# Two of sixteen tiles of a gather taken over by one-hot matmuls instead of one, in a message-passing kernel

## The chip, the cores and the metric

The kernel runs on 1 core of one Trainium2 chip. The metric is the device time of one execution in microseconds. Three runs of the kernel before took 1068.8, 1072.3 and 1074.16 us; the median is 1072.3 us.

## The reference

A graph has 3125 nodes with 128 features and 53125 edges, sorted by their destination. The nodes are normalised and clipped, then two message steps follow, each of which reads the node rows of both ends of every edge, runs a small two-layer network on them and sums the results by destination.

```python
h = jnp.maximum(_layernorm(x, axis=-1), 0.0)
for _ in range(MESSAGE_STEPS):                      # 2
    h_i = h[ei]                                     # ei = src, random
    h_j = h[ej]                                     # ej = dst, sorted
    edge_input = jnp.concatenate([h_i, h_j, edge_attr], axis=-1)
    m_ij = jax.nn.relu(edge_input @ We1 + be1) @ We2 + be2
    m = jax.ops.segment_sum(m_ij, ej, num_segments=N)
    h = h + m
out = x + h + bias
```

## The kernel before

The first layer is linear, so its two node parts are multiplied once per node: the tables P = h W_src and Q = h W_dst stand in HBM, one pair per step. An edge then needs row src of P, row dst of Q and its 32 edge features. Edges are padded to 53248 and cut into 104 groups of 512, each of four tiles of 128 edges. A step is a loop of 26 iterations with four groups (u = 0 to 3) in each; most buffers have four slots, one per u. Lines named here are those of the profile.

What happens to a group:

- GpSimd (POOL) issues one indirect DMA per tile (L331), which gathers 128 rows of P from HBM into `gath`. It starts a group when VectorE has read the slot's last contents, that is, four groups earlier.
- SyncE loads the indices (`src_idx`), the destinations repeated on 64 partitions (`dst_rows`), the edge features (into `lhs`) and 64 rows of Q from the group's first destination (into `rhs`).
- VectorE (DVE) builds one-hot columns of the destinations in `lhs` (`build_picks`, L790) and one-hot rows for the later sum (`onehot`, L798).
- TensorE (PE) multiplies `lhs` by `rhs` into PSUM bank u (`pre_activation`, L546, four fp32 matmuls that the trace shows as eight), which gives Q row, edge part and bias.
- VectorE adds the gathered rows (`add_gathered`, L812, result in `act_in`); ScalarE (ACT) clips at zero (L423).
- TensorE sums the messages of the group into 64 destination nodes (`sum_messages`, L569, and in step 0 the degree counts, L575), two groups later; VectorE adds them to `msgT` (and to `deg_one` in step 0) three groups later (`add_messages`, L824 and L826).

Of the sixteen tiles of an iteration POOL gathers fifteen. The last tile of group 3 (`PE_GROUP`) is fetched by TensorE. P lies in SBUF as a sum of three bf16 parts (`p_parts`, 25 node tiles of 128 nodes by 384 columns). VectorE compares the 128 source numbers of the tile (`src_rows16`) with the node numbers (`build_src_onehot`, L772), which gives 25 one-hot blocks of 128x128 in `src_onehot`, and TensorE accumulates 25 matmuls of 128x384 (`fetch_rows`, L556) in PSUM bank 7. The 25 node tiles are spread over the four groups by `FETCH`: 6, 6, 6 and 7. VectorE then adds the three parts and writes the rows into `gath` (`join_rows`, L779). The source numbers come by a DMA from SyncE, repeated on all partitions, and ScalarE turns them into int16 (`narrow_src_row`, L460).

Each engine runs its own program in the order in which it is written, and they meet in semaphores. In an iteration TensorE does, for u = 0 to 3, the pre-activation of group u, its part of the fetch, and the sum of two groups earlier. Ahead of group 3's it starts the node update of a tile (`update_tiles`, L586 and L587), which waits for VectorE's `msgT`, and at the end of the iteration it finishes it (`finish_tiles`, L597, in step 1 L601 and L602), which waits for `h_tile`, the last work of VectorE's iteration (`update_h`, L838). VectorE does, for each u, the picks of group u+1, the one-hot rows of u, for u = 3 in step 0 the split of P's new rows (L754 to L758) and in both steps `join_rows`, then `add_gathered` of u-1, the source one-hots for the next part of the fetch, and `add_messages` of u-3. Nothing on VectorE passes a waiting instruction.

Of the kernel before, what the change touches and what calls it, by code (L numbers as in the profile page):

```python
# [9 lines left out]
P = 128  # L32
# [3 lines left out]
TILES = 4  # L36
# [7 lines left out]
PE_GROUP = U - 1  # L44
FETCH = [(u * NODE_TILES // U, (u + 1) * NODE_TILES // U) for u in range(U)]
# [14 lines left out]
def gnn_kernel(nc, x, src_groups, dst_groups, dst_row, src_row, group_base, edge_t, we1, be1, we2, be2, bias,  # L60
# [11 lines left out]
    with ctx:  # L72
# [47 lines left out]
        src_rows = sb("src_rows", [P, P], i32)  # L120
        src_rows16 = sb("src_rows16", [P, P], i16)
# [83 lines left out]
        by_dma = [TILES - (u == PE_GROUP) for u in range(U)]  # L205
# [16 lines left out]
        def _(sp):  # L222
# [34 lines left out]
            def load_src_row(s, i, first):  # L257
                if not first:
                    sp.wait_ge(src16_ready, s * ITERS + i)
                end = (PE_GROUP + 1) * EDGE_GROUP  # L260
                sp.dma_start(src_rows[:, :], src_row[bass.ds(i, 1), end - P:end].to_broadcast([P, P])
                             ).then_inc(srcrow_in, 16)
# [101 lines left out]
        def _(act):  # L364
# [89 lines left out]
            def narrow_src_row(s, i, first):  # L454

                turn = s * ITERS + i
                act.wait_ge(srcrow_in, 16 * (turn + 1))
                if not first:
                    act.wait_ge(src_onehot_ready, U * turn)
                nc.scalar.activation(src_rows16[:, :], src_rows[:, :], ACT.Copy).then_inc(src16_ready, 1)  # L460
# [37 lines left out]
        def _(pe):  # L498
# [51 lines left out]
            def fetch_rows(s, i, u, first):  # L550

                pe.wait_ge(src_onehot_ready, U * (s * ITERS + i) + u + 1)
                if u == 0 and not first:
                    pe.wait_ge(rows_joined, s * ITERS + i)
                for t in range(*FETCH[u]):
                    last = nc.tensor.matmul(fetched, src_onehot[:, t, :],  # L556
                                            p_parts[s][:, t, :, :].rearrange("p k c -> p (k c)"),
                                            start=(t == 0), stop=(t == NODE_TILES - 1))
                last.then_inc(rows_fetched, 1)
# [47 lines left out]
            def windowed_iteration(s, i, first, tile, first_tile=False):  # L607
                for u in range(U):
# [4 lines left out]
                    if not (first and s > 0):  # L613
                        fetch_rows(s, i, u, first)
# [34 lines left out]
            for s in range(STEPS):  # L649
                with pe.If(flag == 0):  # L650
                    pe.wait_ge(parts_ready, len(BATCHES) + s * TURNS)
                    if s > 0:
                        for u in range(U):
                            fetch_rows(s, 0, u, False)
# [23 lines left out]
        def _(dve):  # L678
# [88 lines left out]
            def build_src_onehot(s, i, u):  # L767

                if u == 0:
                    dve.wait_ge(src16_ready, s * ITERS + i + 1)  # L770
                t0, t1 = FETCH[u]
                nc.vector.tensor_tensor(src_onehot[:, t0:t1, :],  # L772
                                        src_rows16[:, :].unsqueeze(1).to_broadcast([P, t1 - t0, P]),
                                        node_ids[:, t0:t1, :], ALU.is_equal).then_inc(src_onehot_ready, 1)

            def join_rows(s, i):

                dve.wait_ge(rows_fetched, U * (s * ITERS + i + 1))
# [64 lines left out]
            def windowed_iteration(s, i, first, tile, first_tile=False, last=False):  # L843
                for u in range(U):
# [12 lines left out]
                    if u < U - 1 and not (first and s > 0):  # L857
                        build_src_onehot(s, i, u + 1)
                    if u == U - 1 and not last:
                        build_src_onehot(s, i + 1, 0)  # L860
# [57 lines left out]
            for s in range(STEPS):  # L918
                with dve.If(flag == 0):
# [7 lines left out]
                    for u in range(1 if s == 0 else U):  # L927
                        build_src_onehot(s, 0, u)
# [64 lines left out]
```

## Time and profile before

| | |
|---|---|
| median of three runs | 1072.3 us |
| profiled execution, from its first to its last instruction | 1070.9 us (no other time of it is recorded) |
| PE busy, mean granted clock | 872.1 us (81%), 0.844 |
| POOL busy | 782.7 us (73%), 780 gathers |
| DVE busy | 539.4 us (50%) |
| ACT busy | 185.7 us (17%) |
| fetch matmuls L556 | 1300, 314.3 us busy |
| source one-hots L772 | 208, 117.5 us busy |
| joins L779 | 52, 29.0 us busy, 164.8 us of waiting for PE |

The span is the time between the first and the last instruction. Busy time is counted per engine, and since the ends of matmuls are modelled a busy PE need not be at its peak. The granted clock is that of TensorE: 1.00 is 2.4 GHz and 0.50 is 1.2 GHz; 0.844 is a mean over stretches at the one and at the other.

### The profile page before, as it was taken

The numbers are of one execution on the slowest core, as the hardware profiler recorded it, in microseconds if no ns is written. First come the engines' busy times: TensorE is split into PE (matmuls) and PEld (weight loads), VectorE is DVE, ScalarE is ACT, GpSimd is POOL, SyncE is SP. The second block draws the span as 40 slices with busy tenths as digits, with TensorE's granted clock in tenths as the row PEclk, the third lists the DMA queues.
The fourth block names the chain that finished last, engine by engine and source line by source line (L and its number), as shares of the span: only waits on it lengthen the run. The fifth ranks groups of instructions, "written<-read, shape, count | busy, mean of one in ns | idle before, by whom it ended". The sixth has DMA issues, their size and how long they took to land.

```text
span 1070.9 us, 22741 instructions
## 1 busy us (share of the span) xinstructions
PE 872.1 (81%) x5513; PEld 700.3 (65%) x5513; DVE 539.4 (50%) x1453; ACT 185.7 (17%) x375; POOL 782.7 (73%) x795
## 2 busy tenths in 40 slices
PE   4687898897888979889767778788887978878887
PEld 4566676675666767667636566576766767667665
DVE  7754465555555556555533444443544445445443
ACT  4311111111111111112111111111111111111111
POOL 4577777777777777777727777777777777777774
PEclk9897788789988987989868888887887887888788
DMA  4634444444444444344414444343444434444441
GB/s 132 164 106 108 102 109 110 109 110 110 108 109 104 114 103 112 106 106 112 108 54 100 105 104 108 102 112 97 109 107 105 108 102 105 106 107 105 105 104 49
DMA packets 127283, 113.41 MB, mean 106 GB/s; under 512 B 54998, under 2 KB 94812, under 8 KB 127260
## 3 DMA queue, kind: packets, MB, share of 16 engines
q1 hardware_dynamic: 88236, 55.41, 20.5%
q0 software_dynamic: 24960, 51.17, 18.5%
q10 hardware_dynamic: 14064, 6.56, 2.2%
q8 instruction: 10, 0.16, 0.1%
q14 instruction: 13, 0.11, 0.0%
HBM read 104.83 MB, written 8.19 MB: 106 GB/s over the span
## 4 chain that ended last, share of the span: by engine, by line
PE 32%; DMA 26%; issue 18%; POOL 13%; DVE 5%; DVEq 3%; SPq 2%; POOLq 1%; ACT 0%
DMA gath<-p_tab,src_idx 16%; POOL gath L331 13%; PE bank L546 11%; PE bank L556 10%; DMA src_idx<-src_groups 9%; PE bank L569 5%; DVEq L817 2%; PE bank L586 1%; PE bank L587 1%; DVE gath L779 1%; DVE act_in L812 1%; PE bank L601 1%; DVE h_tile L838 1%; DVE msgT L826 1%; PE bank L508 1%
## 5 line engine op out<-in xcount | busy, mean ns | idle before, releaser
L331 POOL DMA_INDIRECT gath<-p_tab,src_idx x780 | 770.9, 988 | 275.6 <-issue 208.9
L556 PE MATMUL bank<-p_parts,src_onehot 128*128 128x384 bf16 x1300 | 314.3, 391 | 25.4 <-DVE src_onehot L772 22.0
L812 DVE TENSOR_TENSOR act_in<-bank,gath 128x512 f32<-128x512 f32 x208 | 143.4, 689 | 298.8 <-DMA gath<-p_tab,src_idx 125.6
L546 PE MATMUL bank<-rhs,lhs 97*128 97x128 f32 x1664 | 276.1, 317 | 10.5 <-DMA rhs<-q_tab 9.5
L423 ACT ACTIVATE act_in<-act_in 128x512 f32<-128x512 f32 x208 | 130.8, 629 | 765.7 <-DVE act_in L812 762.9
L569 PEld LDWEIGHTS bank<-onehot,act_in 128*128 128x128 f32 x1664 | 248.8, 218 | 22.0 <-issue 10.1
L546 PEld LDWEIGHTS bank<-rhs,lhs 97*128 97x128 f32 x1664 | 237.1, 219 | 32.4 <-issue 15.2
L569 PE MATMUL bank<-onehot,act_in 128*128 128x64 f32 x1664 | 236.5, 292 | 2.2 <-DVE onehot L798 1.8
L556 PEld LDWEIGHTS bank<-p_parts,src_onehot 128*128 128x128 bf16 x1300 | 146.9, 115 | 125.2 <-issue 51.3
L772 DVE TENSOR_TENSOR src_onehot<-src_rows,node_ids 128x768 bf16<-128x768 int16 x208 | 117.5, 566 | 0.0
L779 DVE TENSOR_REDUCE gath<-bank 128x128 f32<-128x384 f32 x52 | 29.0, 558 | 168.7 <-PE bank L556 164.8
L790 DVE TENSOR_SCALAR lhs<-dst_rows,window_node 64x512 f32<-64x512 int32 x208 | 101.0, 486 | 24.3 <-issue 21.3
L586 PE MATMUL bank<-msgT,w 128*128 (+2 forms) x96 | 27.0, 367 | 84.3 <-DVE msgT L826 80.0
L798 DVE TENSOR_TENSOR onehot<-rel,iota_nodes 128x256 f32<-128x256 f32 x208 | 84.8, 408 | 0.0
L586 PEld LDWEIGHTS bank<-msgT,w 128*128 128x128 f32 x96 | 16.1, 211 | 90.3 <-issue 83.1
L826 DVE TENSOR_TENSOR msgT<-msgT,bank 128x64 f32 x208 | 43.3, 208 | 2.7 <-PE bank L569 2.3
L601 PE MATMUL bank<-ident,h_tile 128*128 128x128 f32 x50 | 13.9, 365 | 34.4 <-DVE h_tile L838 34.4
L597 PE MATMUL bank<-w1sd,h_tile 128*128 128x256 f32 x50 | 19.2, 473 | 25.6 <-DVE h_tile L838 25.6
L601 PEld LDWEIGHTS bank<-ident,h_tile 128*128 128x128 f32 x50 | 8.5, 214 | 38.2 <-DVE h_tile L838 38.2
L575 PE MATMUL bank<-onehot,ones 128*1 128x64 bf16 x416 | 29.2, 192 | 0.0
L587 PE MATMUL bank<-deg_one,tail_rows 1*128 (+5 forms) x96 | 28.9, 388 | 0.0
L597 PEld LDWEIGHTS bank<-w1sd,h_tile 128*128 128x128 f32 x50 | 8.4, 208 | 29.7 <-DVE h_tile L838 29.5
(58 smaller groups left out, 265.7 us busy)
## 6 DMA issues: line engine op xcount, KB each, us to landing
dst_rows<-dst_row SPq DMA_DIRECT2D x208, 128.0 KB
lhs<-edge_t SPq DMA_DIRECT2D x208, 64.0 KB
gath<-p_tab,src_idx POOLq DMA_INDIRECT x780
rhs<-q_tab SPq DMA_DIRECT2D x208, 32.0 KB
src_rows<-src_row SPq DMA_DIRECT2D x52, 64.0 KB
src_idx<-src_groups SPq DMA_DIRECT2D x208, 2.0 KB
x_sb<-x SPq DMA_DIRECT2D x6, 256.0 KB, 5.9
p_tab<-stage SPq DMA_DIRECT2D x6, 256.0 KB, 2.3
```

Of the source, the lines that this page charges most:

```text
L331: nc.gpsimd.indirect_dma_start(gath[:, u, j, :], None, p_tab[s], bass.IndirectOffsetOnAxis(ap=src_idx[:, u, j:j + 1], axis=0)).then_inc(ga ...
L423: nc.scalar.activation(act_in[:, u, :, :], act_in[:, u, :, :], ACT.Relu).then_inc(relu_done, 1)
L546: last = nc.tensor.matmul(bank[u][:, j * C:(j + 1) * C], lhs[:, u, j * P:(j + 1) * P], rhs[:, u, :], start=True, stop=True)
L556: last = nc.tensor.matmul(fetched, src_onehot[:, t, :], p_parts[s][:, t, :, :].rearrange("p k c -> p (k c)"), start=(t == 0), stop=(t == N ...
L569: last = nc.tensor.matmul(m[:, 0:WINDOW], act_in[:, u, j, :], onehot[:, u, j, :], start=(j == 0), stop=(j == TILES - 1))
L586: nc.tensor.matmul(bank[6][:, 0:n * P], w2[:, :], msgT[s][:, nodes], start=True, stop=False)
L772: nc.vector.tensor_tensor(src_onehot[:, t0:t1, :], src_rows16[:, :].unsqueeze(1).to_broadcast([P, t1 - t0, P]), node_ids[:, t0:t1, :], ALU ...
L779: nc.vector.tensor_reduce(gath[:, PE_GROUP, TILES - 1, :], fetched.rearrange("p (k c) -> p c k", k=PARTS), AX.X, ALU.add).then_inc(rows_jo ...
L790: nc.vector.tensor_scalar(lhs[0:WINDOW, u, :], dst_rows[:, u, :], window_node[:, bass.ds(k, 1)], None, ALU.is_equal).then_inc(picks_built, 1)
L798: nc.vector.tensor_tensor(onehot[:, u, :, :], rel[:, bass.ds(k, 1), :].rearrange("p g j -> p (g j)").unsqueeze(2) .to_broadcast([P, TILES, ...
L812: nc.vector.tensor_tensor(act_in[:, u, :, :].rearrange("p j c -> p (j c)"), bank[u][:, :], gath[:, u, :, :].rearrange("p j c -> p (j c)"), ...
L826: nc.vector.tensor_tensor(msgT[s][:, bass.ds(base, WINDOW)], msgT[s][:, bass.ds(base, WINDOW)], bank[4 + u % MB][:, 0:WINDOW], ALU.add).th ...
```

## The change

TensorE now fetches two tiles per iteration: the last tile of group 1 and the last tile of group 3. Each has its own 25 node tiles of one-hots and matmuls, spread over two groups (12 and 13): groups 0 and 1 fetch the first, groups 2 and 3 the second. POOL issues 4, 3, 4 and 3 gathers in the four groups. Both fetches accumulate in the same PSUM bank 7, one after the other, so the matmuls of each one wait until VectorE has joined the one before, and there is a join in slot 1 and in slot 3 of VectorE's iteration. `src_rows` holds both tiles' source numbers, loaded by one DMA and narrowed by one ScalarE instruction. The one-hots of a part now wait until the matmuls of two parts earlier have been done. In step 1, where the fetches of the first iteration are done ahead of its loop, only the first tile's are still ahead; the second's stand in the iteration.

```diff
-PE_GROUP = U - 1
-FETCH = [(u * NODE_TILES // U, (u + 1) * NODE_TILES // U) for u in range(U)]
+FETCHES = 2
+SPREAD = U // FETCHES
+FETCH = [(u % SPREAD * NODE_TILES // SPREAD, (u % SPREAD + 1) * NODE_TILES // SPREAD) for u in range(U)]
+PE_GROUPS = [f * SPREAD + SPREAD - 1 for f in range(FETCHES)]
...
-        src_rows = sb("src_rows", [P, P], i32)
-        src_rows16 = sb("src_rows16", [P, P], i16)
+        src_rows = sb("src_rows", [P, FETCHES, P], i32)
+        src_rows16 = sb("src_rows16", [P, FETCHES, P], i16)
...
-        by_dma = [TILES - (u == PE_GROUP) for u in range(U)]
+        by_dma = [TILES - (u in PE_GROUPS) for u in range(U)]
         fetched = bank[7][:, 0:PARTS * C]
...
             def fetch_rows(s, i, u, first):
                 pe.wait_ge(src_onehot_ready, U * (s * ITERS + i) + u + 1)
-                if u == 0 and not first:
-                    pe.wait_ge(rows_joined, s * ITERS + i)
+                if u % SPREAD == 0 and not (u == 0 and s == 0 and first):
+                    pe.wait_ge(rows_joined, FETCHES * (s * ITERS + i) + u // SPREAD)
...
-                    if not (first and s > 0):
+                    if not (first and s > 0 and u < SPREAD):
                         fetch_rows(s, i, u, first)
...
-            def build_src_onehot(s, i, u):
+            def build_src_onehot(s, i, u, first):
                 if u == 0:
                     dve.wait_ge(src16_ready, s * ITERS + i + 1)
+                if u >= SPREAD or not first:
+                    dve.wait_ge(rows_fetched, U * (s * ITERS + i) + u - SPREAD + 1)
                 t0, t1 = FETCH[u]
                 nc.vector.tensor_tensor(src_onehot[:, t0:t1, :],
-                                        src_rows16[:, :].unsqueeze(1).to_broadcast([P, t1 - t0, P]),
+                                        src_rows16[:, u // SPREAD, :].unsqueeze(1).to_broadcast([P, t1 - t0, P]),
                                         node_ids[:, t0:t1, :], ALU.is_equal).then_inc(src_onehot_ready, 1)
-            def join_rows(s, i):
+            def join_rows(s, i, f):
-                dve.wait_ge(rows_fetched, U * (s * ITERS + i + 1))
-                nc.vector.tensor_reduce(gath[:, PE_GROUP, TILES - 1, :], fetched.rearrange("p (k c) -> p c k", k=PARTS),
+                dve.wait_ge(rows_fetched, U * (s * ITERS + i) + (f + 1) * SPREAD)
+                nc.vector.tensor_reduce(gath[:, PE_GROUPS[f], TILES - 1, :], fetched.rearrange("p (k c) -> p c k", k=PARTS),
                                         AX.X, ALU.add).then_inc(rows_joined, 1)
-                dve.wait_ge(rows_joined, s * ITERS + i + 1)
+                dve.wait_ge(rows_joined, FETCHES * (s * ITERS + i) + f + 1)
...
-                        if u == PE_GROUP:
-                            join_rows(s, i)
+                        if u in PE_GROUPS:
+                            join_rows(s, i, PE_GROUPS.index(u))
                         add_gathered(s, seq, it, (u - 1) % U, first and s == 0)
```

The lines of the changed kernel are 19 to 22 lower in number than those of before (fetch L535, join L760, source one-hots L753, `add_gathered` L793, `h_tile` L819).

On TensorE, in the loop that makes most of step 0, the end of an iteration before (from the pre-activation of group 2 on):

```order
L542 REGISTER_ALU
L546 MATMUL bank<-rhs,lhs 128x128 x4
L556 MATMUL bank<-p_parts,src_onehot 128x384 x6
L569 MATMUL bank<-onehot,act_in 128x64 x4
L575 MATMUL bank<-onehot,ones 1x64 x4
```

and the same place now:

```order
L521 REGISTER_ALU
L525 MATMUL bank<-rhs,lhs 128x128 x4
L533 REGISTER_ALU
L535 MATMUL bank<-p_parts,src_onehot 128x384 x12
L548 MATMUL bank<-onehot,act_in 128x64 x4
L554 MATMUL bank<-onehot,ones 1x64 x4
```

The order of the matmuls is the same; a group has 12 fetch matmuls in place of 6 (13 in place of 7 or 6 in the odd groups), and the new register instruction belongs to the wait for the join of the first tile.

On VectorE, slot 1 of the same loop before (picks of group 2, one-hot rows, the sum with the gathered rows of group 0, source one-hots for the fetch part of group 2):

```order
L790 TENSOR_SCALAR lhs<-dst_rows,window_node 64x512
L798 ISA [waits msgs_summed]
L798 TENSOR_TENSOR onehot<-rel,iota_nodes 128x256
L807 ISA [waits pre_done]
L812 TENSOR_TENSOR act_in<-bank,gath 128x512 [waits msgs_summed,gathered0]
L772 TENSOR_TENSOR src_onehot<-src_rows,node_ids 128x768
```

and now:

```order
L771 TENSOR_SCALAR lhs<-dst_rows,window_node 64x512
L779 ISA [waits msgs_summed]
L779 TENSOR_TENSOR onehot<-rel,iota_nodes 128x256
L760 TENSOR_REDUCE gath<-bank 128x128 [waits rows_fetched]
L762 ISA
L788 ISA [waits pre_done,rows_joined]
L793 TENSOR_TENSOR act_in<-bank,gath 128x512 [waits msgs_summed,gathered0]
L753 TENSOR_TENSOR src_onehot<-src_rows,node_ids 128x1536 [waits rows_fetched]
```

A join now stands in slot 1 between the one-hot rows and the sum of group 0, and the source one-hots behind it are twice as wide.

## Rows read from the trace of the kernel before

**Rows 1.** The page: span, and busy time, share and instructions of each engine.

```profile
span 1070.9 us, 22741 instructions
PE 872.1 (81%) x5513; PEld 700.3 (65%) x5513; DVE 539.4 (50%) x1453; ACT 185.7 (17%) x375; POOL 782.7 (73%) x795
```

**Rows 2.** Waits: engine, line, for whom, us in total, times, longest.

```profile
POOL gath L331 <- issue: 208.9, 685, 0.3
DVE gath L779 <- PE bank L556: 164.8, 50, 5.7
```

**Rows 3.** The joins: all of L779, and two of DVE's timeline around the steps' boundary.

```profile
L779 DVE TENSOR_REDUCE gath<-bank x52: 543/558/559, 53.3 to 1059.5; 128x128 f32<-128x384 f32 x52
...
538.46 0.56 DVE L779 TENSOR_REDUCE gath<-bank 128x128 f32<-128x384 f32 x1 [3.94 <-issue]
...
592.03 0.56 DVE L779 TENSOR_REDUCE gath<-bank 128x128 f32<-128x384 f32 x1 [1.65 <-PE bank L556]
```

**Rows 4.** Timeline of PE, step 0, full clock: start, us, line, what, idle before.

```profile
358.25 0.48 PE L586 MATMUL bank<-msgT,w 128*128 x2 [0.41 <-DVE msgT L826]
...
359.07 1.16 PE L546 MATMUL bank<-rhs,lhs 97*128 97x128 f32 x8
360.07 1.30 PE L556 MATMUL bank<-p_parts,src_onehot 128*128 128x384 bf16 x7
...
363.74 0.70 PE L597 MATMUL bank<-w1sd,h_tile 128*128 128x256 f32 x2 [1.32 <-DVE h_tile L838]
364.40 1.15 PE L546 MATMUL bank<-rhs,lhs 97*128 97x128 f32 x8
365.39 1.14 PE L556 MATMUL bank<-p_parts,src_onehot 128*128 128x384 bf16 x6
366.37 1.00 PE L569 MATMUL bank<-onehot,act_in 128*128 128x64 f32 x8
...
367.50 1.16 PE L546 MATMUL bank<-rhs,lhs 97*128 97x128 f32 x8
```

**Rows 5.** Timeline of PE, end of step 1, full clock.

```profile
1040.94 0.49 PE L601 MATMUL bank<-ident,h_tile 128*128 128x128 f32 x2 [1.00 <-DVE h_tile L838]
...
1041.76 1.15 PE L546 MATMUL bank<-rhs,lhs 97*128 97x128 f32 x8
...
1044.56 1.11 PE L546 MATMUL bank<-rhs,lhs 97*128 97x128 f32 x8
```

**Rows 6.** Groups by shape, 145 to 540 us: count, busy us, mean ns, idle before.

```profile
L772 DVE TENSOR_TENSOR src_onehot<-src_rows,node_ids 128x768 bf16<-128x768 int16 x60 | 33.0, 550 | 0.0
...
L772 DVE TENSOR_TENSOR src_onehot<-src_rows,node_ids 128x896 bf16<-128x896 int16 x21 | 12.9, 615 | 0.0
```

**Rows 7.** Timeline of DVE, the join of the same iteration as in rows 4.

```profile
361.41 0.56 DVE L779 TENSOR_REDUCE gath<-bank 128x128 f32<-128x384 f32 x1 [1.64 <-PE bank L556]
...
362.61 0.55 DVE L772 TENSOR_TENSOR src_onehot<-src_rows,node_ids 128x768 bf16<-128x768 int16 x1
...
363.40 0.29 DVE L838 TENSOR_TENSOR h_tile<-hT,bank 128x128 f32<-128x128 f32 x1
```

**Rows 8.** Timeline of PE, a group of step 0 at half clock.

```profile
85.00 2.08 PE L546 MATMUL bank<-rhs,lhs 97*128 97x128 f32 x8
...
91.12 1.16 PE L546 MATMUL bank<-rhs,lhs 97*128 97x128 f32 x8
```

**Rows 9.** Stretches of each step: sum, busy (instructions) by engine, clock, DMA share, GB/s.

```profile
155.00:540.00 385.00, 330.79 (x2207) 262.37 (x2205) 207.16 (x588) 65.40 (x137) 293.53 (x298) 0.87 0.42 108
...
580.00:1035.00 455.00, 372.00 (x2255) 302.81 (x2255) 214.04 (x518) 70.88 (x140) 347.48 (x353) 0.84 0.41 105
```

**Rows 10.** The same view, single microseconds around two idle gaps of PE.

```profile
345.00:346.00 1.00, 0.00 (x0) 0.00 (x0) 1.00 (x5) 0.63 (x1) 0.69 (x2) 1.00 0.56 176
...
347.00:348.00 1.00, 1.00 (x6) 1.00 (x6) 1.00 (x3) 0.38 (x1) 0.79 (x1) 0.52 0.28 66
...
365.00:366.00 1.00, 1.00 (x9) 0.77 (x9) 0.30 (x2) 0.07 (x1) 0.69 (x2) 1.00 0.25 70
```

More of the change, by code:

```diff
@@ L259, in load_src_row @@
                     sp.wait_ge(src16_ready, s * ITERS + i)
-                end = (PE_GROUP + 1) * EDGE_GROUP
-                sp.dma_start(src_rows[:, :], src_row[bass.ds(i, 1), end - P:end].to_broadcast([P, P])
-                             ).then_inc(srcrow_in, 16)
+                sp.dma_start(src_rows[:, :, :].rearrange("p f e -> p (f e)"),
+                             src_row[bass.ds(i, 1), :].to_broadcast([P, FETCHES * P])).then_inc(srcrow_in, 16)
             def load_window(s, i, u):
@@ L459, in narrow_src_row @@
                     act.wait_ge(src_onehot_ready, U * turn)
-                nc.scalar.activation(src_rows16[:, :], src_rows[:, :], ACT.Copy).then_inc(src16_ready, 1)
+                nc.scalar.activation(src_rows16[:, :, :], src_rows[:, :, :], ACT.Copy).then_inc(src16_ready, 1)
             def windowed_iteration(s, i, tile, first_tile=False, last=False):
@@ L652, in _ @@
                     if s > 0:
-                        for u in range(U):
+                        for u in range(SPREAD):
                             fetch_rows(s, 0, u, False)
@@ L853, in windowed_iteration @@
                         it = rows_before(s, i + (u >= 1), (u - 1) % U)
-                        if u == PE_GROUP:
-                            join_rows(s, i)
+                        if u in PE_GROUPS:
+                            join_rows(s, i, PE_GROUPS.index(u))
                         add_gathered(s, seq, it, (u - 1) % U, first and s == 0)
-                    if u < U - 1 and not (first and s > 0):
-                        build_src_onehot(s, i, u + 1)
+                    elif u in PE_GROUPS:
+                        join_rows(s, i, PE_GROUPS.index(u))
+                    if u < U - 1 and not (first and s > 0 and u + 1 < SPREAD):
+                        build_src_onehot(s, i, u + 1, first and s == 0)
                     if u == U - 1 and not last:
-                        build_src_onehot(s, i + 1, 0)
+                        build_src_onehot(s, i + 1, 0, False)
                     if u >= 3 or not first:
@@ L926, in _ @@
                         dve.wait_ge(deg_ready, 1)
-                    for u in range(1 if s == 0 else U):
-                        build_src_onehot(s, 0, u)
+                    for u in range(1 if s == 0 else SPREAD):
+                        build_src_onehot(s, 0, u, s == 0)
                     if s > 0:
@@ L978 @@
         "dst_row": row(dst),
-        "src_row": src.reshape(ITERS, U * EDGE_GROUP),
+        "src_row": np.ascontiguousarray(src.reshape(ITERS, U, TILES, P)[:, PE_GROUPS, TILES - 1]).reshape(ITERS, FETCHES * P),
         "group_base": row(dst[::EDGE_GROUP].copy()),
```

## The prediction

> **What bounds the kernel now.** I read first the page's span and busy shares [rows 1]. PE is the busiest engine, POOL second. The waits say which of them sets the pace. POOL's idle time ahead of its gathers is nearly all its own issue gap, never above 0.3 us [rows 2], so POOL runs back to back, while PE has real idle gaps: 1.32 us ahead of the node update's end [rows 4], and 54.2 us in 385 of step 0 and 83 us in 455 of step 1 [rows 9]. Next, the length of an iteration. The last join of step 0 starts at 538.46 and the first of the kernel at 53.3 us, 25 iterations apart: 19.41 us each. In step 1, 592.03 to 1059.5 is 24 iterations: 19.48 us each [rows 3]. With fifteen gathers per iteration that is 1.29 us per gather. So POOL bounds both loops, and PE is the second bound. How far behind it is decides the case.
>
> **PE's own cycle at full clock.** Starts of consecutive pieces give their real cost, as the modelled ends overlap. In step 0 [rows 4] a group costs 3.10 us (364.40 to 367.50): pre-activation 0.99, six fetch matmuls 0.98 (0.163 us each), message sum and counts 1.13. Start of the update 0.82 (358.25 to 359.07), end of it 0.66 (363.74 to 364.40). Without the fetch an iteration is 4 x (3.10 - 0.98) + 0.82 + 0.66 = 9.96 us, with 25 fetch matmuls (4.08) 14.0 us. In step 1 a group is 2.80 us (1041.76 to 1044.56) and the update's end 0.82 us [rows 5]: 4 x 1.82 + 0.82 + 0.82 = 8.92, with 25 fetch matmuls 13.0 us. PE has slack today, 5 to 6 us per iteration at full clock, and that slack also hides its slow stretches.
>
> **The change, part by part.**
>
> POOL: one gather less, 14 x 1.29 = 18.1 us per iteration. Nothing is gained beyond that, since its issue is serial. The gathers of a slot can start when `act_in` of the slot has been made an iteration earlier, and four slots give them over ten microseconds of lead in a cycle of 20 us, so I expect no gather to be late.
>
> PE, matmuls: 25 more per iteration, 4.08 us at full clock, on the engine that has 18.1 us to fill. Step 0: 18.1 us. Step 1: 17.1 us. Already level with POOL's new floor, without any wait.
>
> PE, waits. Two places per iteration are handed from PE to DVE and back, and nothing on PE passes a waiting instruction.
> (a) The end of the iteration, there today. After the last fetch DVE joins, adds group 2, builds source one-hots, adds messages and makes `h_tile`; PE has only the sum of group 1 to do meanwhile and then idles 1.32 us [rows 4, 7]. The one-hot in that chain grows from 6 to 12 node tiles. One of 768 columns takes 550 ns, one of 896 takes 615 ns [rows 6], so a node tile is 65 ns and twelve take 0.94 us: +0.39 us. The gap becomes 1.7 us. In step 1 PE's group is 0.3 us shorter, the sum having no counts [rows 4, 5], and DVE's chain loses its degree add (I take 0.1 us): 1.9 us.
> (b) New, in the middle. Fetch part 2 needs bank 7 back, and its one-hots, which DVE builds behind the new join. From the end of part 1: join and add 1.20 us (361.41 to 362.61) [rows 7], one-hots of 12 tiles 0.94, hand-over some 0.10: 2.25 us. PE does meanwhile a message sum and a pre-activation, 1.13 + 0.99 less the 0.16 by which the last matmul's end lies behind the next start: 1.96 us. Stall 0.3 us in step 0. In step 1 the sum is 0.3 us shorter: stall 0.6 us.
> The update's start waits for `msgT`; DVE has then two one-hots (0.94 and 1.0), one picks, one onehot and one add behind the join, which ends just about when PE has finished part 2 and the sum: 0 us, up to 0.3.
>
> DVE: one more join (0.56 us) and 25 more one-hot blocks (1.6 us) per iteration. It is 50% busy [rows 1] and waits 165 us for PE's last fetch [rows 2], so apart from (a) and (b) this lies in idle time. ACT's narrowing is twice as wide, off the path; the repeated source DMA is twice as large, one per iteration, and asked for an iteration ahead.
>
> Cycle at full clock: step 0 18.1 + 1.7 + 0.3 = 20.1 us; step 1 17.1 + 1.9 + 0.6 = 19.6 us. Against 19.41 and 19.48 that is +0.7 and +0.1 us.
>
> The clock. Until now slow stretches of TensorE fell into its slack. Now they lie on the path. A group of step 0 with seven fetch matmuls takes 6.12 us at 1.2 GHz (85.00 to 91.12) [rows 8] against 3.10 + 0.16 = 3.26 us at 2.4 GHz, a factor of 1.88, so that each microsecond spent at the low level loses 1 - 1/1.88 = 0.47 us. How much will be at the low level? Today the mean grant is 0.87 in step 0 (26% of the time low) with PE idle 14.1%, and 0.84 (32%) with PE idle 18.2% [rows 9]. After an idle gap the clock is sometimes lower: the gap of 1.1 us around 345 to 346 is followed by 0.52, that of 1.32 us before 363.74 by 1.00 [rows 10]. The longest gap of an iteration will be 1.7 to 1.9 us in place of today's mix of 1.3 and up to some 3 us. Upper end, low share in proportion to idle time (2.0 of 20.1, 2.5 of 19.6): 18% and 22%, cycles of 20.1/(1 - 0.47 x 0.18) = 22.0 and 19.6/(1 - 0.47 x 0.22) = 21.9 us. Lower end: no low clock, 20.1 and 19.6. A gap of this length is nearer to those that bring a low stretch in some iterations only, so I take 12%: 20.1/0.944 = 21.3 and 19.6/0.944 = 20.8 us.
>
> The Trainium skill ("TensorE: Matmul & The Clock Gate", section "A second HAM failure mode: psum-queue depth-cycling") says that short idle times between groups of matmuls are enough to make the clock go back and forth; by that rule the gaps at (a) and (b) cost clock in many iterations and the time would be toward the upper end. Rows 10 show it for one gap and not for the other.
>
> Ends of the steps: the second tile of the first iteration, about 4 us of matmuls per step, falls in step 1 where PE waits for the first gathers; I take 2 us in all.
>
> Sum: 25 x (21.3 - 19.4) = 47.5, 25 x (20.8 - 19.5) = 32.5, ends 2: +82 us on the span of 1070.9, 1153 us. The median of the runs lies 1.4 us above that span, so 1154 us, 7.6% slower.
>
> **Rivals.**
> 1. PE stays at 2.4 GHz nearly throughout, because it is busy 90% of the time. For: long stretches without gaps are at 1.00 today. Against: rows 10, and the gaps stay. Time: 25 x 0.7 + 25 x 0.1 + 2 = +22, 1094 us.
> 2. The low clock comes back in nearly every iteration, in proportion to idle time. 25 x 2.6 + 25 x 2.4 + 2 = +127, 1199 us. For: that is today's proportion in both steps. Against: the gaps over 2 us, which lie in it today, go.
> 3. Not slower: POOL remains the bound. One mechanism: the hand-overs (a) and (b) are covered, since DVE gets ahead and PE has the full clock. Place: the end of the iteration. It decides if the cycle of PE falls under 19.4 us, that is if more than 0.7 us of the 2.0 us of stalls goes at full clock in step 0. With all gone both steps run at POOL's 18.1: 50 x -1.3 = -67, 1005 us. Against it: the chain of (a) is there today, with idle DVE ahead of it, and only gets longer; PE's bare work alone is 18.1 us in step 0.
> 4. The halves meet: full clock in both steps and half of the stalls covered, cycles of 19.1 to 19.4 us; 1060 to 1077 us, no change or nearly so.
>
> **How the numbers follow.** Forecast (1110 to 1185) 0.64; rival 1 (1085 to 1110) 0.18; rival 2 (above 1185) 0.10; rival 3 0.03; rival 4 0.05. The predicted time is 1154 us. The range 1094 to 1192 us runs from rival 1's value to the middle between 1185 and rival 2's; what lies outside is rivals 3 and 4, the lower part of rival 1 and most of rival 2. About 0.5%, 5.4 us, is what a measurement of this kernel can tell from no change. Faster: rival 3 and a third of rival 4, 0.04. Same: 0.04. Slower: 0.92.
>
> **What the profile will show.** PE's L556 (now L535) 2600 matmuls and some 600 us busy. POOL no longer back to back: idle ahead of L331's successor by `act_in` of DVE or by the indices, 2 to 3 us per iteration. Joins 104, iterations 21.3 and 20.8 us apart in the two steps. PE's idle time ahead of the update's end about 1.7 us at full clock, and a new one of 0.3 to 0.6 us ahead of the fetch, put down to `src_onehot`. Mean grant about 0.92 in the loops. The forecast is wrong if POOL is still back to back, if PE's gap at (a) has gone, or if the grant is 1.00 or under 0.88 in the loops.

## The result: 5.2% slower, and the profile after

The changed kernel takes 1129.0 us (median of 4 runs, 1117.6 to 1131.2) against 1071.6 us for the kernel before (4 runs). The ratio is 1.052, 95% interval 1.048 to 1.056. Forecast were 1154 us, a range of 1094 to 1192 us and slower with 0.92. The profiled execution took 1127.97 us with a span of 1126.1 us, 55.2 us more than the 1070.9 of [rows 1].

The page of the changed kernel, first the span, busy times and the granted clock in 40 slices (tenths), then the costliest groups:

```profile
span 1126.1 us, 25725 instructions
PE 976.6 (87%) x6813; PEld 750.5 (67%) x6813; DVE 643.4 (57%) x1505; ACT 195.6 (17%) x375; POOL 822.1 (73%) x743
...
PEclk9899999999999999999989999999898999989999
...
L310 POOL DMA_INDIRECT gath<-p_tab,src_idx x728 | 810.3, 1113 | 283.8 <-issue 210.5
L535 PE MATMUL bank<-p_parts,src_onehot 128*128 128x384 bf16 x2600 | 476.8, 335 | 39.7 <-DVE src_onehot L753 35.4
```

PE is at 87% and the clock row is nearly all nines. The last two rows hold the case. PE has its 2600 matmuls. POOL has 728 gathers in place of 780 and is still busier than before, 822.1 against 782.7 us [rows 1], because a gather takes 1113 ns. I had reckoned 18.1 us per iteration for POOL at the old price.

Which engine holds the other up is read from the adds on VectorE, which need the gathered rows. Here is what they waited for the gathers, before and now (us in total, times, longest), and POOL's own waits now:

```profile
DVE act_in L812 <- DMA gath<-p_tab,src_idx: 125.6, 67, 4.9
...
DVE act_in L793 <- DMA gath<-p_tab,src_idx: 9.3, 7, 2.5
...
POOL gath L310 <- issue: 210.5, 679, 2.1
...
POOL gath L310 <- DVE act_in L793: 34.5, 39, 3.5
```

Before, 67 adds waited for gathers, now 7, and none of them between 155 and 555 us, in step 0. The changed kernel is held up by PE and its hand-overs with VectorE.

Four starts of the second tile's join give the cycles, as the two of [rows 3] did before:

```profile
57.75 0.56 DVE L760 TENSOR_REDUCE gath<-bank 128x128 f32<-128x384 f32 x1 [3.48 <-PE bank L535]
...
562.24 0.56 DVE L760 TENSOR_REDUCE gath<-bank 128x128 f32<-128x384 f32 x1 [3.40 <-PE bank L535]
...
610.94 0.56 DVE L760 TENSOR_REDUCE gath<-bank 128x128 f32<-128x384 f32 x1 [1.52 <-PE bank L535]
...
1115.17 0.56 DVE L760 TENSOR_REDUCE gath<-bank 128x128 f32<-128x384 f32 x1 [4.17 <-PE bank L535]
```

Step 0: (562.24 - 57.75)/25 = 20.18 us per iteration against 19.41, +19 us in all. Step 1: (1115.17 - 610.94)/24 = 21.01 against 19.48, +37 us. The rest, start, boundary and end, comes to -1 us.

One iteration of step 0 on PE, which answers to [rows 4]:

```profile
361.42 2.12 PE L535 MATMUL bank<-p_parts,src_onehot 128*128 128x384 bf16 x12
...
370.27 2.12 PE L535 MATMUL bank<-p_parts,src_onehot 128*128 128x384 bf16 x12 [0.35 <-issue]
...
377.31 1.00 PE L548 MATMUL bank<-onehot,act_in 128*128 128x64 f32 x8
378.24 0.28 PE L554 MATMUL bank<-onehot,ones 128*1 128x64 bf16 x4
380.16 1.22 PE L576 MATMUL bank<-w1sd,h_tile 128*128 128x256 f32 x2 [1.65 <-DVE h_tile L819]
```

and the two waits in an iteration of step 1:

```profile
1004.49 2.12 PE L535 MATMUL bank<-p_parts,src_onehot 128*128 128x384 bf16 x12 [0.78 <-DVE src_onehot L753]
...
1014.10 0.49 PE L580 MATMUL bank<-ident,h_tile 128*128 128x128 f32 x2 [1.92 <-DVE h_tile L819]
```

Both waits of the prediction are there: 1.65 us ahead of the update's end (forecast 1.7) and a new one ahead of the second fetch (0.35 us to the modelled end, 0.5 us between starts; forecast 0.3). In step 1 they are 1.92 and 0.78 us, or 2.1 and 0.95 us between starts. The stretches of [rows 9], here for the changed kernel (sum, busy by engine, clock, DMA share, GB/s):

```profile
155.00:555.00 400.00, 361.20 (x2659) 274.82 (x2660) 246.51 (x607) 68.96 (x138) 316.49 (x275) 1.00 0.41 103
600.00:1080.00 480.00, 415.38 (x2761) 321.52 (x2759) 252.98 (x526) 73.38 (x136) 354.66 (x328) 0.94 0.38 99
```

The clock stayed at its high level in this stretch of step 0. In step 1 it was at the low level for 12% of the time, since a mean of 0.94 between 1.00 and 0.50 takes (1 - 0.94) x 2. Idle time of PE was 9.7% and 13.5%.

### The profile page after: what moved, and what is told of

Read it like the earlier page. It is cut to its first block, busy times and chain, and to the rows that moved or that the text cites. A ratio compares the mean times of both kernels' runs of the same rounds, so it can differ in the third digit from the quotient of the medians.

```text
span 1126.1 us, 25725 instructions
## 1 busy us (share of the span) xinstructions
PE 976.6 (87%) x6813; PEld 750.5 (67%) x6813; DVE 643.4 (57%) x1505; ACT 195.6 (17%) x375; POOL 822.1 (73%) x743
## 3 DMA queue, kind: packets, MB, share of 16 engines
q1 hardware_dynamic: 88236, 58.82, 19.4%
## 4 chain that ended last, share of the span: by engine, by line
PE 71%; DVE 13%; issue 6%; DVEq 6%; DMA 4%; POOL 1%; SPq 0%; ACT 0%; ACTq 0%; POOLq 0%
PE bank L535 38%; PE bank L525 15%; PE bank L548 9%; DVE src_onehot L753 5%; DVEq L798 4%; DVE gath L760 4%; PE bank L566 2%; DMA gath<-p_tab,src_idx 2%; PE bank L576 2%; PE bank L565 2%; PE bank L580 1%; DVE h_tile L819 1%; PE bank L554 1%; DVE act_in L793 1%; POOL gath L310 1%
## 5 line engine op out<-in xcount | busy, mean ns | idle before, releaser
L310 POOL DMA_INDIRECT gath<-p_tab,src_idx x728 | 810.3, 1113 | 283.8 <-issue 210.5
L535 PE MATMUL bank<-p_parts,src_onehot 128*128 128x384 bf16 x2600 | 476.8, 335 | 39.7 <-DVE src_onehot L753 35.4
L535 PEld LDWEIGHTS bank<-p_parts,src_onehot 128*128 128x128 bf16 x2600 | 256.6, 101 | 208.5 <-issue 57.6
L760 DVE TENSOR_REDUCE gath<-bank 128x128 f32<-128x384 f32 x104 | 58.0, 558 | 404.8 <-PE bank L535 401.0
L525 PE MATMUL bank<-rhs,lhs 97*128 97x128 f32 x1664 | 251.1, 297 | 9.8 <-DMA rhs<-q_tab 8.9
L525 PEld LDWEIGHTS bank<-rhs,lhs 97*128 97x128 f32 x1664 | 216.0, 202 | 29.4 <-issue 10.6
L548 PEld LDWEIGHTS bank<-onehot,act_in 128*128 128x128 f32 x1664 | 213.3, 192 | 14.0 <-issue 0.9
L548 PE MATMUL bank<-onehot,act_in 128*128 128x64 f32 x1664 | 208.4, 268 | 0.1
L753 DVE TENSOR_TENSOR src_onehot<-src_rows,node_ids 128x1536 bf16<-128x1536 int16 x208 | 203.2, 977 | 0.0
L793 DVE TENSOR_TENSOR act_in<-bank,gath 128x512 f32<-128x512 f32 x208 | 142.3, 684 | 31.7 <-DVE gath L760 9.4
L779 DVE TENSOR_TENSOR onehot<-rel,iota_nodes 128x256 f32<-128x256 f32 x208 | 84.9, 408 | 0.1
L554 PE MATMUL bank<-onehot,ones 128*1 128x64 bf16 x416 | 28.9, 191 | 0.0
L439 ACT ACTIVATE src_rows<-src_rows 128x256 int16<-128x256 int32 x52 | 21.6, 416 | 15.5 <-DVE src_onehot L753 15.5
```

The costliest lines, as they stand in the source:

```text
L310: nc.gpsimd.indirect_dma_start(gath[:, u, j, :], None, p_tab[s], bass.IndirectOffsetOnAxis(ap=src_idx[:, u, j:j + 1], axis=0)).then_inc(ga ...
L525: last = nc.tensor.matmul(bank[u][:, j * C:(j + 1) * C], lhs[:, u, j * P:(j + 1) * P], rhs[:, u, :], start=True, stop=True)
L535: last = nc.tensor.matmul(fetched, src_onehot[:, t, :], p_parts[s][:, t, :, :].rearrange("p k c -> p (k c)"), start=(t == 0), stop=(t == N ...
L548: last = nc.tensor.matmul(m[:, 0:WINDOW], act_in[:, u, j, :], onehot[:, u, j, :], start=(j == 0), stop=(j == TILES - 1))
L753: nc.vector.tensor_tensor(src_onehot[:, t0:t1, :], src_rows16[:, u // SPREAD, :].unsqueeze(1).to_broadcast([P, t1 - t0, P]), node_ids[:, t ...
L760: nc.vector.tensor_reduce(gath[:, PE_GROUPS[f], TILES - 1, :], fetched.rearrange("p (k c) -> p c k", k=PARTS), AX.X, ALU.add).then_inc(row ...
```

## Experiments

The theory behind the prediction (A) says that PE's cycle, matmuls and waits, is all that holds the changed kernel up, with POOL's floor at 18.1 us. The profile after suggests a rival (B): the source one-hots, doubled on VectorE, make POOL's gathers longer, so that the gather saved is paid for on POOL itself. Eleven runs on the chip follow. Ratios are to the kernel before, run on the same chip.

### Fourteen gathers and nothing else; one-hots twice; all but two matmuls of one fetch left out

**Fourteen gathers.** Edit, on the kernel before:

```diff
-        by_dma = [TILES - (u == PE_GROUP) for u in range(U)]
+        by_dma = [TILES - (u in (1, PE_GROUP)) for u in range(U)]
...
+            nc.gpsimd.memset(gath[:, 1, TILES - 1, :], 0.0)
```

> The kernel before with fourteen gathers per iteration; the fifteenth tile (last of group 1) is left out and its rows stay zero, so this is the price of the gather alone, with no work put in its place. Theory A (POOL's gathers cost 1.29 us each with their issue gap, whatever the other engines do): a cycle of 14 x 1.29 = 18.1 us in both steps, 50 x -1.3 = -65 us, 1006 us (1000 to 1020). Theory B (source one-hots of VectorE that run beside a gather make it longer): the same here, since VectorE's work is that of before, 1006 us.

Measured: 1021.2 us, ratio 0.954 (0.951 to 0.958).

```profile
L332 POOL DMA_INDIRECT gath<-p_tab,src_idx x728 | 730.0, 1003 | 259.6 <-issue 186.0
```

Both theories said 1006 us and were 15 us too low. Of that 728 x 0.015 = 11 us are gathers of 1003 in place of 988 ns; they also waited 41 us for their indices, against 34 before. That a gather got longer because VectorE's unchanged work now fell into a shorter cycle would fit, and is not shown. What leaving one gather out is worth is about 50 us, not 65.

**One-hots twice.** Edit, on the kernel before, in `build_src_onehot`:

```diff
+                dve.wait_ge(again, U * (s * ITERS + i) + u)
+                nc.vector.tensor_tensor(src_again[:, 0:t1 - t0, :],
+                                        src_rows16[:, :].unsqueeze(1).to_broadcast([P, t1 - t0, P]),
+                                        node_ids[:, t0:t1, :], ALU.is_equal).then_inc(again, 1)
```

> The kernel before with every source one-hot made twice on VectorE, once into a scratch tile that nobody reads: VectorE gets 2.3 us more of that work per iteration, PE and POOL get none. Theory A (VectorE's work beside POOL is free, it is half idle): 1070 to 1078 us, gathers of 988 ns as before. Theory B (a one-hot instruction, whose two inputs lie in SBUF, holds up a gather's descriptor work for about its own length): mean gather 1.11 to 1.15 us, some 2 us more per iteration, 1150 to 1190 us.

Measured: 1109.9 us, ratio 1.036 (1.031 to 1.041). The gathers of this run, on the page:

```profile
L333 POOL DMA_INDIRECT gath<-p_tab,src_idx x780 | 810.3, 1039 | 273.8 <-issue 218.2
```

Nothing was added on PE or POOL, and the mean gather went from 988 to 1039 ns. 780 x 0.051 = 40 us, which is the whole difference. So the added instructions on VectorE lengthen the gathers. Theory B holds in kind. Its size was wrong: 2.3 us more of one-hots per iteration stretched the gathers by 0.8 us, not by some 2.

**No second matmuls.** Edit, on the changed kernel, in `fetch_rows`: 2 of the 25 matmuls of one tile, the first of the two, are left.

```diff
-                for t in range(*FETCH[u]):
+                for t in ([0], [NODE_TILES - 1], range(*FETCH[2]), range(*FETCH[3]))[u]:
```

> The changed kernel with 2 instead of 25 fetch matmuls for the first of the two tiles (its rows are wrong); one-hots, joins, waits and the fourteen gathers stay. It takes 3.75 us of TensorE's work out of each iteration. Theory A (TensorE's cycle is all that holds the changed kernel up, POOL's floor is 18.1 us): POOL's floor, 1006 to 1015 us. Theory B (POOL's fourteen gathers take 1.11 us plus 0.3 each beside the doubled one-hots, 19.8 us): 1075 to 1095 us, so that taking the matmuls away gives back only half or so of what the change cost.

Measured: 1072.1 us, ratio 1.003 (1.000 to 1.006). Theory A's 1006 to 1015 us falls. Without the matmuls of one of its two tiles the changed kernel is as fast as the kernel before and no faster. Its gathers and the waits that say what bounds it (engine, line, releaser: us in total, times, longest):

```profile
L310 POOL DMA_INDIRECT gath<-p_tab,src_idx x728 | 784.0, 1077 | 259.0 <-issue 199.0
...
POOL gath L310 <- issue: 199.0, 653, 0.3
```

POOL is back to back, at 1077 ns a gather. The account of the change is thus: one gather less, 1071 to 1021 us (-50); one-hots, second join and their wider buffers, 1021 to 1072 us (+51, of which 728 x 0.074 = 54 us is the longer gather, so all of it, within the spread of the runs); 23 matmuls and what they delay, 1072 to 1129 us (+57). The last part holds longer gathers too, 1077 to 1113 ns.

Single gathers show it. Two of the changed kernel, with the one-hots that DVE built beside them:

```profile
329.13 1.01 POOL L310 DMA_INDIRECT gath<-p_tab,src_idx  x1 [0.30 <-issue]
329.90 0.41 DVE L779 TENSOR_TENSOR onehot<-rel,iota_nodes 128x256 f32<-128x256 f32 x1
...
330.44 2.22 POOL L310 DMA_INDIRECT gath<-p_tab,src_idx  x1 [0.31 <-issue]
330.83 1.00 DVE L753 TENSOR_TENSOR src_onehot<-src_rows,node_ids 128x1664 bf16<-128x1664 int16 x1
...
332.43 0.41 DVE L779 TENSOR_TENSOR onehot<-rel,iota_nodes 128x256 f32<-128x256 f32 x1
```

The undisturbed price is 0.94 us. The second took 1.28 us more while a source one-hot of 1.00 us ran and, behind it, the picks and the one-hot rows for the sum (L779). Both kinds of one-hot read two tensors that lie in SBUF. All gathers that start after 60 us, sorted by the one-hots that ran during them in the timelines (number, mean us):

| kernel | neither kind | source one-hot only | one-hot rows only | both |
|---|---|---|---|---|
| before | 391, 0.95 | 168, 0.98 | 91, 1.09 | 110, 1.06 |
| changed | 393, 0.94 | 114, 1.19 | 67, 1.20 | 133, 1.51 |
| one-hots twice | 318, 0.94 | 241, 0.98 | 97, 1.14 | 104, 1.34 |

In the changed kernel none of the 393 gathers beside neither kind took over 0.95 us, though 144 of them ran beside other work of VectorE, mostly joins and adds. The Trainium skill ("SBUF — State Buffer", section "Who interferes with whom") says that a VectorE instruction with two inputs in SBUF contends with a GpSimd instruction that reads SBUF, and that the shared ports are an exclusive lock. The trace agrees in kind: the gathers that got long are those beside such instructions. But meeting one is not enough: 72 of the 114 gathers beside a source one-hot alone took at most 1.0 us. The gather at 320.83 lay under a one-hot from 321.00 on and took 0.95 us, while the next one took 1.74:

```profile
320.83 0.95 POOL L310 DMA_INDIRECT gath<-p_tab,src_idx  x1 [0.30 <-issue]
321.00 1.01 DVE L753 TENSOR_TENSOR src_onehot<-src_rows,node_ids 128x1664 bf16<-128x1664 int16 x1
...
322.08 1.74 POOL L310 DMA_INDIRECT gath<-p_tab,src_idx  x1 [0.30 <-issue]
322.20 0.47 DVE L771 TENSOR_SCALAR lhs<-dst_rows,window_node 64x512 f32<-64x512 int32 x1
322.59 0.41 DVE L779 TENSOR_TENSOR onehot<-rel,iota_nodes 128x256 f32<-128x256 f32 x1
```

The 1.74 us lay beside one-hot rows (from 322.59) as well as beside the picks. Where in a gather it is sensitive stays open.

### The order on VectorE

Four kernels move work of VectorE ahead of the joins of the changed kernel. None adds or removes any.

**Both moved.** In slots 1 and 3 the next source one-hot comes ahead of the join, in slot 3 `h_tile` too:

```diff
+                    if u in PE_GROUPS:
+                        next_onehot()
+                    if u == U - 1 and tile:
+                        update_h(s, i - LAG, first_tile and s == 0)
                     if u >= 1 or not first:
...
-                if tile:
-                    update_h(s, i - LAG, first_tile and s == 0)
```

> The changed kernel with VectorE's order altered: in slots 1 and 3 the next source one-hots are made ahead of the join, and in slot 3 the node update's h_tile too. By this both of TensorE's gaps (1.65 us before the update's end, 0.5 us ahead of the second fetch) should go, and the clock stay at 1.00. TensorE's bare work is 18.2 us per iteration in step 0 and 17.1 us in step 1. Theory A (POOL's floor 18.1 us): 1006 to 1018 us. Theory B (POOL's floor 19.5 to 19.8 us): 1070 to 1095 us. If the gaps did not set the changed kernel's time at all: 1129 us. The wait for the shared PSUM bank: with the one-hots ready early it stands alone ahead of the second fetch, and if the shared bank costs something an idle time of TensorE shows there.

Measured: 1083.2 us, ratio 1.011 (1.007 to 1.014). The number lies where theory B put it. Both of PE's gaps were gone; the idle time before the fetch that is put down to the one-hots fell from 35.4 to 6.2 us in the whole kernel, and no wait for the join of the shared bank took its place.

```profile
L310 POOL DMA_INDIRECT gath<-p_tab,src_idx x728 | 799.9, 1099 | 256.8 <-issue 196.9
```

14 x (1.099 + 0.30) = 19.6 us is the cycle measured in both steps. The clock was not at 1.00, as I had expected without the gaps, but at 0.95 and 0.93 in the two steps.

**h_tile alone moved.** Edit: of the above only the lines with `update_h`.

> The changed kernel with only the node update's h_tile moved ahead of the join in slot 3; the source one-hots stay behind the joins. TensorE's gap at the end of the iteration (1.65 us in step 0, 1.9 us in step 1) should go, the one ahead of the second fetch (0.5 and 0.8 us) stay. If the large gap and the low clock it brings are what separates 1129 us from the 1083 us of the order with both moved: 1085 to 1100 us. If the middle gap weighs as much: about 1106 us or more. TensorE's own cycle would be 18.7 us, so POOL's gathers (1.1 us plus 0.3) should be the bound and back to back, with TensorE's gap now ahead of the update's start.

Measured: 1051.0 us, ratio 0.980 (0.975 to 0.986). It is 78 us faster than the changed kernel, 20 us faster than the kernel before, and beat all my numbers. Page and stretches:

```profile
L310 POOL DMA_INDIRECT gath<-p_tab,src_idx x728 | 764.8, 1051 | 258.9 <-issue 199.3
...
155.00:520.00 365.00, 352.78 (x2626) 272.66 (x2626) 241.10 (x593) 67.71 (x133) 283.00 (x270) 0.99 0.44 111
590.00:1000.00 410.00, 372.94 (x2641) 290.34 (x2640) 243.55 (x501) 67.45 (x130) 317.08 (x305) 0.99 0.42 108
```

The clock is 0.99 in both steps. The middle gap is still there, 0.35 us in step 0 and 0.28 to 0.78 us in step 1, and costs nothing that shows, because POOL is the bound again: 14 x (1.051 + 0.30) = 18.9 us, and the joins are 18.92 us apart in both steps. Why it beats the order with both moved is in the gathers too: 728 x (1.099 - 1.051) = 35 us, of 32 measured. The difference stands in the gathers beside a source one-hot alone: 137 of 0.95 us here, 152 of 1.22 us there.

The gap is not the whole gain over the changed kernel. The gathers became shorter too, 1113 to 1051 ns. At the changed kernel's gathers, 1.15 us in step 0 and 1.08 us in step 1 (316.49/275 and 354.66/328 in its stretches), POOL alone would need 14 x 1.45 = 20.3 and 14 x 1.38 = 19.3 us per iteration. So in step 0 closing the gap would have gained next to nothing without the shorter gathers. That the new order made them shorter is seen; how is not shown.

**h_tile and slot 1's one-hot.** As with both moved, but slot 3's one-hot stays behind its join.

```diff
-                    if u in PE_GROUPS:
+                    if u == PE_GROUPS[0]:
                         next_onehot()
```

> The 1051 us order (h_tile ahead of the join in slot 3) with the source one-hot of slot 1 ahead of its join too, that of slot 3 left behind it. TensorE loses its middle gap (0.5 us in step 0, 0.8 us in step 1), and its own cycle becomes 17.9 and 17.2 us. If TensorE bounds the 1051 us order: 1025 to 1040 us. If POOL is right behind (14 gathers of 1.05 us plus 0.3, 18.9 us), or the one-hots' new place lets more of them meet a gather, as with both moved: mean gather 1.06 to 1.1 us, 1045 to 1085 us.

Measured: 1061.2 us, ratio 0.991 (0.989 to 0.994). Mean gather 1064 ns. The middle gap is gone, and the kernel is 10 us slower than with it: 728 x 0.013 = 9 us of longer gathers. So PE does not bound the 1051 us order.

**One-hots alone moved.** Edit: only the lines with `next_onehot`.

> The changed kernel with only the source one-hots of slots 1 and 3 moved ahead of the joins; h_tile stays the last work of the iteration. TensorE's end gap should fall from 1.65 to 0.75 us in step 0 and the middle gap go; its cycle would be 19.0 us at full clock. If TensorE's cycle decided: 1065 to 1075 us. If the place of the one-hots against POOL's gathers decides, as the 1083 us of both moved suggests: 1083 us or more, mean gather 1.09 to 1.12 us. An idle time of TensorE ahead of the second fetch put down to the join would show what the shared PSUM bank costs.

Measured: 1115.0 us, ratio 1.043 (1.038 to 1.049). I missed this one, forecast at 1065 to 1075 us if PE's cycle decided. The gap was to fall to 0.75 us; here is DVE's chain behind the join in step 0, and the gap:

```profile
374.92 0.56 DVE L760 TENSOR_REDUCE gath<-bank 128x128 f32<-128x384 f32 x1 [1.94 <-PE bank L535]
375.51 0.69 DVE L793 TENSOR_TENSOR act_in<-bank,gath 128x512 f32<-128x512 f32 x1
...
376.42 0.21 DVE L805 TENSOR_TENSOR deg_one<-deg_one,bank 1x64 f32 x1 [0.22 <-issue]
...
376.91 0.29 DVE L819 TENSOR_TENSOR h_tile<-hT,bank 128x128 f32<-128x128 f32 x1
...
377.25 0.70 PE L576 MATMUL bank<-w1sd,h_tile 128*128 128x256 f32 x2 [1.32 <-DVE h_tile L819]
```

From the join to `h_tile` it takes 1.99 us, against 2.33 us in the changed kernel. A one-hot of 0.95 us was taken out and the chain got only 0.34 us shorter, because idle time of VectorE now stands ahead of `deg_one` and of `h_tile`, in the first case put down to issue. `deg_one` needs a register read from SBUF (`window_base`), which the one-hot may have covered; that is not shown. So the gap was 1.32 us, not 0.75. The clock took the rest: 0.96 and 0.93 in the two steps, where the changed kernel with its longer gap had 1.00 and 0.94. The gathers were short (1060 ns, 19.0 us per iteration) and the cycle 20.1 and 20.4 us: this kernel and the changed one are bound by PE, and the end gap is what they share. The second theory of the expectation, 1083 us or more by longer gathers, has the time but not the reason, as it wanted 1090 to 1120 ns.

**The same edit on the kernel before.** `update_h` ahead of `join_rows` in slot 3:

```diff
                         if u == PE_GROUP:
+                            if tile:
+                                update_h(s, i - LAG, first_tile and s == 0)
                             join_rows(s, i)
```

> The kernel before (one tile fetched by TensorE) with the node update's h_tile moved ahead of its join, as in the run that took 1051 us with two tiles. If the kernel before is bound by POOL's fifteen gathers, as its trace says, closing TensorE's gap gives nothing: 1066 to 1074 us, cycle 19.4 us. If the order alone was worth the gain: 1050 us or less, and two tiles would be worth nothing.

Measured: 1065.0 us, ratio 0.996 (0.994 to 0.999). PE's idle time moved to the start of the update (80 us before, 130 us now for `msgT`). The edit is worth 0.4% where POOL bounds with fifteen gathers, with gathers of 977 in place of 988 ns, and 7% in the changed kernel. So the second tile on TensorE is worth 14 us (1065.0 to 1051.0) in the better order, and costs 57 us in the order it was given.

### Two more

**Count matmuls in step 1.** The four small matmuls (L554) of a group run in step 1 too:

```diff
-                if s == 0:
+                if True:
                     for j in range(TILES):
```

> The changed kernel with the four small count matmuls of a group in step 1 too, where nobody reads them: 0.2 to 0.3 us more TensorE work per group, 0.8 to 1.2 us per iteration. In the changed kernel step 0 has them and stays at a granted clock of 1.00 (cycle 20.4 us at full clock), step 1 does not and has 0.94 (cycle 21.0 us). Theory C (step 1 is slow by its clock, and the clock drops because its gaps are longer, 1.9 and 0.8 us, and its work sparser): with the counts step 1 looks like step 0, grant near 1.00, cycle 20.5 us, 12 us faster: 1112 to 1122 us. Theory D (the clock in step 1 drops for another reason, such as the two small update matmuls at its end): the work only adds, 1129 to 1150 us, grant still about 0.94.

Measured: 1147.1 us, ratio 1.070 (1.066 to 1.074), 18 us slower than the changed kernel. The clock in step 1 rose, in 620 to 1080 us from 0.93 to 0.96, and the gaps shrank to 1.71 and 0.43 us, but not enough to pay for the added work. Theory C's time falls; the time lies in theory D's range, at a clock that D did not expect. That the shorter gap goes with the higher clock is seen here; that it is the cause is not shown, as the work changed too, and the order with both moved had no such gap and 0.95 and 0.93.

**One-hots with a scalar operand.** 50 instructions of 128 columns instead of 4 wide ones:

```diff
-                nc.vector.tensor_tensor(src_onehot[:, t0:t1, :],
...
+                for t in range(t0, t1):
+                    last = nc.vector.tensor_scalar(src_onehot[:, t, :], src_rows16[:, u // SPREAD, :], node_id[:, t:t + 1],
+                                                   None, ALU.is_equal)
+                last.then_inc(src_onehot_ready, 1)
```

> The order with both moved ahead of the join (1083 us), and each source one-hot of 12 or 13 node tiles made by 12 or 13 instructions of 128 columns that compare the tile's source numbers with one node number per partition (a scalar operand), in place of one wide instruction with two tensors in SBUF. Theory E (a long instruction with two SBUF tensors is what holds up a gather): mean gather back at 0.95 to 1.02 us, TensorE's cycle of 18.3 us decides, 1010 to 1035 us. Theory F (any VectorE work on SBUF of that kind holds a gather up, or the fixed cost of 50 small instructions, at 60 to 150 ns each, makes VectorE late): 1075 us or slower.

Measured: 1108.8 us, ratio 1.034 (1.030 to 1.039). An instruction of 128 columns takes 271 ns, so the set costs 456 us of VectorE in place of 204, and VectorE is at 80% of the span.

```profile
L310 POOL DMA_INDIRECT gath<-p_tab,src_idx x728 | 767.3, 1054 | 306.8 <-issue 203.4
...
L754 DVE TENSOR_SCALAR src_onehot<-src_rows,node_id 128x128 bf16<-128x128 int16 x2600 | 455.8, 271 | 2.9 <-PE bank L535 2.7
```

> The kernel before with the same replacement (25 small instructions in place of 4 wide ones per iteration, fifteen gathers). Theory E: mean gather from 0.988 to about 0.95 us, 15 x 0.04 = 0.6 us per iteration, 1035 to 1045 us. Theory F: 1070 us or slower.

The same in the kernel before. Measured: 1094.6 us, ratio 1.022 (1.018 to 1.026).

```profile
L331 POOL DMA_INDIRECT gath<-p_tab,src_idx x780 | 792.6, 1016 | 276.1 <-issue 218.5
```

Theory E's numbers fall: the gathers got longer (988 to 1016 ns) rather than shorter. Its mechanism does not. Sorted as above, 275 gathers ran beside source one-hots of the new form alone and took 0.95 us in the mean, that is, undisturbed. The time went into the gathers beside the one-hot rows (L799 here), which kept their two tensors in SBUF: 200 with a mean of 1.20 us, against 201 with 1.07 us in the kernel before, 26 us, where 780 x 0.028 = 22 us is the whole. Why those grew is not shown.

## Why the prediction came out, step by step

The span was forecast at 1153 us and measured at 1126.1, 27 us less: step 0 gave 28 us less than forecast (+19 for +47.5), step 1 4 us more (+37 for +32.5), the ends 3 us less (-1 for +2).

- **POOL bounds the kernel before.** Right. The fifteen gathers reproduce its cycle, and closing PE's gap there gave 0.4%.
- **PE's bare work, 18.1 and 17.1 us.** Right. In the iteration of step 0 from 359.73 to 380.16 us at full clock, 20.43 us, take off the two stalls (1.72 and 0.5 us between starts) and 18.2 us are left. In step 1 an iteration at full clock takes 19.95 us, and without 2.1 and 0.95 us 16.9 us are left. 2600 matmuls, but 477 us busy, not 600: I took the busy time of the old mixed clock.
- **Gap (a), 1.7 and 1.9 us.** Right: 1.65 and 1.92 us.
- **Gap (b), 0.3 and 0.6 us.** Right in kind, but too small: 0.5 and 0.95 us between starts. Between the join and the add behind it 0.2 us of waiting for the join stands, which does not stand in slot 3.
- **The cycle at full clock, 20.1 and 19.6 us.** 20.4 and 19.95 us, by (b) and, in step 1, (a) between starts. The mean of step 0, 20.18 us, is lower than 20.4 since its first three iterations took 17.5 to 18.1 us.
- **Low clock for 12% of the time.** This is the term that was mis-sized. Step 0 had next to none, step 1 had 12%. In step 0 I added 21.3 - 20.1 = 1.2 us per iteration for it, 30 us in all, and that is more than the 27 us by which the span came out below the forecast. The proportion of idle time to low clock that held in both steps of the kernel before (14.1% to 26% and 18.2% to 32%) did not carry over (9.7% to 0% in step 0).
- **Step 1, 20.8 us.** 21.0 us measured: 19.95 us at full clock and 1.1 us of low clock, forecast 1.2.
- **POOL, 18.1 us.** Wrong, and that it did not show in the time is luck. The price of a gather is not fixed: in the changed kernel it is 1113 ns in place of 988. In step 0 POOL was back to back as well: 14 x (1.15 + 0.30) = 20.3 us, just under PE's 20.4. The step that failed is the one on DVE, "apart from (a) and (b) this lies in idle time": idle time on VectorE is free for VectorE, not for POOL.
- **The signs of being wrong.** Two of the three came true in step 0: POOL still back to back, and a grant of 1.00. Two to three microseconds of idle time of POOL per iteration were forecast; step 0 had none beyond its issue gaps. The gaps (a) and (b) and the 2600 matmuls came as forecast.
- **Rival 3, not slower with the stalls gone, 1005 us.** It can be had by another order, and its price was wrong: 1051 us, because it took the 18.1 us as POOL's floor.
- **The rivals on the clock.** Rival 1 (full clock throughout, 1094 us) was right for step 0 and wrong for step 1, rival 2 for neither.

What stays open: why the order with both moved makes the gathers 48 ns longer than the one with `h_tile` alone. Both do the same work, and only the place of the one-hots against the gathers differs. Also open is what sets the clock: a gap of 1.65 us per iteration left it at 1.00 in step 0, one of 1.92 us went with 0.94 in step 1, one of 1.32 us with 0.96 (one-hots alone moved) and none at that place with 0.95 (both moved). The length of the gap does not order them.

## What to carry to other kernels

Before work is moved from one engine to another, count what the second engine's new cycle is with every hand-over in it. Here the engine that took the work had 18.2 us of its own and 2.2 us of waits, and one operation moved past a wait gave 78 us, with shorter gathers as a part of it. An operation that releases a waiting engine is worth trying ahead of a wait that it doesn't need, one at a time: `h_tile` gained there, and the one-hots moved with it cost 10 to 32 us by longer gathers. And a busy share says nothing on whether an engine's idle time is free for the others: run the added work alone, with nobody reading its result, as the doubled one-hots did.

## What the runs showed of the hardware

A gather's time on GpSimd is 0.94 us undisturbed and up to 2.2 us in the changed kernel beside VectorE's one-hots. Over nine kernels that are bound by POOL the cycle is within 0.3 us the number of gathers times mean gather plus 0.30 us of issue:

| kernel | gathers per iteration | mean gather, ns | product, us | cycle of step 0, us |
|---|---|---|---|---|
| before | 15 | 988 | 19.3 | 19.4 |
| fourteen gathers | 14 | 1003 | 18.2 | 18.2 |
| one-hots twice | 15 | 1039 | 20.1 | 20.3 |
| no second matmuls | 14 | 1077 | 19.3 | 19.5 |
| both moved | 14 | 1099 | 19.6 | 19.6 |
| h_tile moved | 14 | 1051 | 18.9 | 18.9 |
| h_tile and slot 1 | 14 | 1064 | 19.1 | 19.3 |
| before, h_tile moved | 15 | 977 | 19.2 | 19.4 |
| before, scalar operand | 15 | 1016 | 19.7 | 20.0 |

A VectorE instruction of 128 int16 columns with a scalar operand takes 271 ns, where the wide form with two tensors takes 78 ns for the same 128 columns (203.2 us for 2600 node tiles).
